# A perceiver block on one core: the context is turned by 32x32 block transposes of VectorE, from loads onto partition quadrants, instead of by TensorE

## The chip, the cores and the metric

The kernel runs on one core of one Trainium2 chip. The engines are named as the profile names them: PE (TensorE, with PEld for its weight loads), DVE (VectorE), ACT (ScalarE), POOL (GpSimd) and SP (SyncE, which here only issues DMAs). The metric is device time in microseconds (us) of one execution; the median of several runs is compared.

## The reference

One perceiver layer on x [32, 32, 1024], with a context of [32, 257, 1024], all in float32. There are 32 batches, 32 query heads and 8 key and value heads of 32 columns.

```python
def reference(x, ctx_4096, Wq, Wk, Wv, Wo, eta, gate_w, expert_w):
    # cross attention: queries from the normalized x, keys and values from the context
    q = (layernorm(x) @ Wq)          # 32 heads of 32
    k, v = ctx_4096 @ Wk, ctx_4096 @ Wv   # 8 heads of 32, each for 4 query heads
    probs = softmax(q k^T / sqrt(32))     # over the 257 rows of the context
    x = x + (probs v) @ Wo
    # attention of the rows of a batch over each other
    y = layernorm(x); logits = y y^T
    x = x + eta * softmax(max(logits) - logits) @ y + y
    # two of eight experts for each row
    n = layernorm(x); w_e = softmax over the top two of n @ gate_w
    x = x + sum_e w_e * (n @ expert_w[e])
    return x
```

The order of the 257 context rows doesn't matter to the result, as long as keys and values have the same order.

## The kernel before

Every product in full precision is made of three passes of rounded operands (`PASSES`): each float32 operand is split into a high part (a conversion on ACT) and a low part (the difference, on DVE), and high x high, high x low and low x high are summed in PSUM. Engines are programmed separately, each with its own list of instructions in a fixed order, and wait for each other by semaphores. `attend` is the first part of the kernel; a second function, `finish`, follows with the output projection, the row attention and the experts. The change touches `attend` alone (and shared names).

**Start (some 115 us).** x is normalized, turned on PE and multiplied by Wq in four groups; the q of each group are stored to a scratch in DRAM. Wk and Wv (`wkv_raw`) are loaded and split. The last row of each batch's context (row 256, `cl`, 32 rows in one tile) is treated by itself.

**The loop.** There are B + 2 = 34 steps of NG = 8 slots. In step b the PE computes, interleaved slot by slot:
- `project(b, s)`: in slots 0 and 1 the second half of the keys of batch b, in slots 2 to 5 its values, in slots 6 and 7 the first half of the keys of batch b + 1. Each slot has twelve matmuls of 256 columns, in two halves;
- at the beginning of slot s the scores of one key head of batch b - 1 (line 856), from the tiles qcat and kcat. DVE takes the maximum (line 635), ACT the exponential (line 487), DVE normalizes (`normalize`, lines 625 and 627);
- `turn_prob`: the probabilities of an earlier slot are turned on PE (line 767) and copied from PSUM to pT by DVE or ACT (line 273; `turned_by_scalar` says which are ACT's). One PSUM tile serves all turns, so a turn waits for the copy of the one before;
- in slot 2 `times_values` (line 786): the product of probabilities and values of batch b - 2;
- `turn_context` (line 711): in slots 1, 3, 5 and 7 four 128x128 transposes of the context of the next batch. A tile of 128 partitions holds rows 2p and 2p + 1 of the context in partition p, all 1024 columns. The result, two chunks of 128 columns by 256 rows, comes to one of two PSUM banks (`cT_ps`), from which ACT writes the high part (`context_high`, line 442) and DVE the low part (`context_low`, line 569).

**The way of the keys.** When the keys of batch b are complete (slot 1 of step b), ACT and DVE split them into kT (lines 493 and 650, in slot 2), POOL adds the last row's key, and SP stores the two parts to a scratch in DRAM (`k_scratch`, line 337). Once these have landed, SP loads them back in four DMAs, each to 32 partitions, as the stacked tile kcat (line 343). Slot 0 of step b + 1 waits for kcat. This is also the order of the SP queue: per step first the load of a context (line 319, two batches ahead, two buffers), then the two stores, then the four loads of kcat. In the last step with keys, four loads of Wo stand ahead of these.

```python
sp.wait_ge(cT_done, 4 * b + 4)
sp.dma_start(cx[:, b % 2, :, :].rearrange("p a n -> p (a n)"), context_rows(context, b + 2)).then_inc(cx_loaded[b % 2], 16)
```

The program of `attend` that the change touches:

Of the kernel before, what the change touches and what calls it, by code (L numbers as in the profile page):

```python
# [20 lines left out]
P = 128  # L21
B = 32
# [13 lines left out]
PASSES = ((0, 0), (0, 1), (1, 0))  # L36

# [17 lines left out]
class Shared:  # L55


    def __init__(self, nc, ctx):
# [7 lines left out]
        self.cx = self.at("cx", STAGE, [P, 2, 2, D])  # L66
# [15 lines left out]
        self.cx_loaded = [sem("cx_loaded0"), sem("cx_loaded1")]  # L82
# [62 lines left out]
def context_rows(context, b):  # L145
    return context[b:b + 1, 0:2 * P, :].rearrange("o (p a) n -> p (o a n)", a=2)
# [12 lines left out]
def turned_by_scalar(a):  # L159
    return (1, 3, 4, 6, 7) if a == B - 1 else (1, 4, 7)  # L160
# [12 lines left out]
def attend(nc, sh, x, wq, wk, wv, wo, context, q_dram, k_dram, vlast_dram):  # L173
# [4 lines left out]
    with ExitStack() as ctx:  # L178
# [27 lines left out]
        cl = sh.at("cl", extra + 48 * KB, [B, D])  # L206
        cT = [sh.at("cT_" + part, LOW0 + i * half, [P, 2, KC, 2 * P], F32R) for i, part in enumerate("hl")]
# [21 lines left out]
        cT_ps, k_ps, v_ps, s_ps = banks[0:2], banks[2], banks[3], banks[4:6]  # L229
# [21 lines left out]
        cT_done, cT_h_ready, cT_l_ready = sem("cT_done"), sem("cT_h_ready"), sem("cT_l_ready")  # L251
# [24 lines left out]
        def _(sp):  # L276
# [10 lines left out]

            load_x(0)
# [18 lines left out]
            for b in range(2):  # L307
                sp.dma_start(cx[:, b, :, :].rearrange("p a n -> p (a n)"), context_rows(context, b)).then_inc(cx_loaded[b], 16)
# [15 lines left out]
            for b in range(B):  # L324
# [8 lines left out]
                load_context(b)  # L333
# [16 lines left out]
            sp.wait_ge(cT_done, 4 * B)  # L350
# [58 lines left out]
        def _(act):  # L409
# [14 lines left out]
            def wkv_high(*chunks):  # L424
                for n in range(2):
                    act.wait_ge(wkv_loaded[n], 16)
                for c in chunks:
                    act.activation(wkv[0][:, c, :], wkv_raw[:, c, :], ACT.Copy).then_inc(wkv_h_ready, 1)
# [43 lines left out]
            for m in range(4):  # L472
                context_high(0, m)
            context_high(1, 0)
            act.wait_ge(pads_ready, 4)

            for b in range(STEPS):
                project, next_one, heads, rest = stage(b)
                par = b % 2
                for s in range(NG):  # L480
                    if next_one and s in (2, 4, 6):
                        context_high(b + 1, s // 2)
                    if s == 0 and 1 <= b and next_one:
                        context_high(b + 1, 0)
# [34 lines left out]
                    if (b, s) == (B - 2, 7):  # L519
                        act.wait_ge(cT_done, 4 * B)  # L520
# [6 lines left out]
        def _(dve):  # L527
# [38 lines left out]
            def context_low(b, m):  # L566
                dve.wait_ge(cT_h_ready, 4 * b + m + 1)
                high = cT[0][:, b % 2, 2 * m:2 * m + 2, :].rearrange("p a n -> p (a n)").bitcast(F32)
                dve.tensor_tensor(cT[1][:, b % 2, 2 * m:2 * m + 2, :].rearrange("p a n -> p (a n)"), cT_ps[m % 2][:, :],
                                  high, ALU.subtract).then_inc(cT_l_ready, 1)  # L570
# [47 lines left out]
            for m in range(4):  # L618
                context_low(0, m)
            context_low(1, 0)  # L620
# [8 lines left out]
            for b in range(STEPS):  # L629
                project, next_one, heads, rest = stage(b)  # L630
                par = b % 2
                for s in range(NG):
# [3 lines left out]
                    if next_one and s in (2, 4, 6):  # L636
# [1161 lines left out]
```

## Time and profile before

| | |
|---|---|
| median of 3 runs | 1073.28 us (1070.55 to 1075.49) |
| span of the profiled execution, first to last instruction | 1067.7 us |
| the median's distance from that span | 5.6 us |
| busy in the span: PE, DVE, ACT, POOL | 1043.5, 634.3, 477.1, 238.8 us |
| the loop of 34 steps | from about 122 to 697 us |
| context transposes on PE | 512, line 711 |
| DMAs of the loop, KB each, median us to landing | context 1024 KB, 7.1; kT_h store 258 KB, 2.4; kT_l store 258 KB, 2.6; kcat load 258 KB, 4.2; qcat load 128 KB, 3.1 |

The profiled execution's own time outside its span isn't recorded, so the span stands for it. Matmuls are pipelined: a matmul's duration in a timeline is longer than the time until the next one starts, and the start times tell the pace. On DVE and ACT an instruction may start shortly before the record of the one before it ends. In a timeline the bracket at the end of a line gives the engine's idle time before the instruction and what released it. A wait of PE for a DMA alone appears there as "issue".

### The profile page before, as it was taken

What the parts mean: (1) busy time and instruction counts of PE and PEld (TensorE: products, weight loads), DVE (VectorE), ACT (ScalarE), POOL (GpSimd) and SP (SyncE); (2) the same over time, 40 slices, a digit from 0 to 9 for tenths busy, and PEclk for the clock granted to TensorE, in tenths of its full rate; (3) what the DMA queues carried; (4) which work ended last, traced back from release to release, by engine and by line L of the source; (5) the groups of instructions that cost most, each with busy time, mean ns of one, the idle gap of its engine ahead of it and who ended that gap; (6) DMA issues with size and microseconds to landing.
All of it is one profiled execution on the core that took longest, in us unless ns stands there. A gap on an engine that the chain in (4) does not pass through costs nothing.

```text
span 1067.7 us, 25475 instructions
## 1 busy us (share of the span) xinstructions
PE 1043.5 (98%) x9059; PEld 955.9 (90%) x9060; DVE 634.3 (59%) x1665; ACT 477.1 (45%) x1129; POOL 238.8 (22%) x413
## 2 busy tenths in 40 slices
PE   9999999999999999999999999799999899999996
PEld 9999999999999999999999999677777688888885
DVE  6641266666666666666666667768888444454220
ACT  4321255555555555545555556532325154554331
POOL 2000212121212121212121211045354323222332
PEclk9999999999999999999999999999999999999998
DMA  9424577565656666565657666365438697577332
GB/s 340 148 80 143 185 244 205 161 198 168 192 171 188 179 181 181 179 184 175 189 172 199 227 170 196 104 225 97 105 92 250 150 338 235 145 257 248 81 77 38
DMA packets 78572, 189.47 MB, mean 177 GB/s; under 512 B 16480, under 2 KB 27104, under 8 KB 74368
## 3 DMA queue, kind: packets, MB, share of 16 engines
q1 hardware_dynamic: 64096, 154.15, 46.5%
q0 software_dynamic: 14368, 33.88, 13.1%
q8 instruction: 69, 1.13, 0.5%
q14 instruction: 39, 0.32, 0.1%
HBM read 148.66 MB, written 44.56 MB: 181 GB/s over the span
## 4 chain that ended last, share of the span: by engine, by line
PE 92%; DMA 2%; DVE 2%; issue 1%; POOL 1%; ACT 0%; POOLq 0%; SPq 0%; DVEq 0%; ACTq 0%
PE bank L1751 18%; PE bank L728 17%; PE bank L719 17%; PE bank L680 9%; PE bank L1589 8%; PE bank L767 6%; PE bank L711 5%; PE bank L786 4%; PE bank L856 3%; PE bank L1657 1%; DMA out_x<-x 1%; PE bank L1623 1%; PE bank L756 1%; PE bank L1666 1%; PE bank L1601 1%
## 5 line engine op out<-in xcount | busy, mean ns | idle before, releaser
L487 ACT ACTIVATE prob<-bank,nmax 128x257 f32<-128x257 f32 x256 | 121.8, 476 | 237.8 <-DVE nmax L635 237.8
L635 DVE TENSOR_REDUCE nmax<-bank 128x1 f32<-128x257 f32 x256 | 108.8, 425 | 153.9 <-PE bank L856 153.8
L728 PE MATMUL bank<-wkv_h,cT_h 128*128 128x256 f32 x512 | 154.5, 302 | 0.0
L719 PE MATMUL bank<-cT_h,wkv_h 128*128 128x256 f32 x512 | 154.3, 301 | 0.0
L728 PE MATMUL bank<-wkv_h,cT_l 128*128 128x256 f32 x512 | 144.6, 282 | 0.0
L719 PE MATMUL bank<-cT_h,wkv_l 128*128 128x256 f32 x512 | 144.3, 282 | 0.0
L728 PE MATMUL bank<-wkv_l,cT_h 128*128 128x256 f32 x512 | 144.1, 282 | 0.0
L719 PE MATMUL bank<-cT_l,wkv_h 128*128 128x256 f32 x512 | 144.0, 281 | 0.0
L382 POOL DMA_DIRECT2D qcat<-q_scratch x128 | 70.2, 555 | 271.5 <-PE bank L856 268.4
L1751 PE MATMUL bank<-w_h,rows_h 128*128 x272 | 108.7, 400 | 0.0
L1751 PE MATMUL bank<-w_l,rows_h 128*128 x272 | 107.3, 394 | 0.0
L1751 PE MATMUL bank<-w_h,rows_l 128*128 x272 | 107.3, 394 | 0.0
L767 PE MATMUL bank<-ident,prob 128*128 128x128 f32 x512 | 99.6, 276 | 3.6 <-DVE pT L273 1.9
L1484 DVE TENSOR_TENSOR rows_l<-bank,rows_h 128x512 fp32r<-128x512 f32 x42 | 26.9, 682 | 121.5 <-ACT rows_h L1280 121.5
L627 DVE TENSOR_SCALAR prob<-prob,rsums 128x257 f32<-128x257 f32 x256 | 92.0, 359 | 9.1
L728 PEld LDWEIGHTS bank<-wkv_h,cT_h 128*128 128x128 f32 x512 | 97.3, 190 | 0.0
L719 PEld LDWEIGHTS bank<-cT_l,wkv_h 128*128 128x128 f32 x512 | 97.2, 190 | 0.0
L728 PEld LDWEIGHTS bank<-wkv_l,cT_h 128*128 128x128 f32 x512 | 97.2, 190 | 0.0
L719 PEld LDWEIGHTS bank<-cT_h,wkv_h 128*128 128x128 f32 x512 | 96.9, 189 | 0.0
L719 PEld LDWEIGHTS bank<-cT_h,wkv_l 128*128 128x128 f32 x512 | 96.8, 189 | 0.0
L728 PEld LDWEIGHTS bank<-wkv_h,cT_l 128*128 128x128 f32 x512 | 96.7, 189 | 0.0
L442 ACT ACTIVATE cT_h<-bank 128x512 fp32r<-128x512 f32 x128 | 76.6, 599 | 36.9 <-PE bank L711 36.9
(223 smaller groups left out, 2387.2 us busy)
## 6 DMA issues: line engine op xcount, KB each, us to landing
kcat<-k_scratch SPq DMA_DIRECT2D x128, 258.0 KB, 4.2
cx<-in_context SPq DMA_DIRECT2D x32, 1024.0 KB, 7.1
raw<-in_expert_w SPq DMA_DIRECT2D x48, 512.0 KB, 7.0
qcat<-q_scratch POOLq DMA_DIRECT2D x128, 128.0 KB, 3.1
k_scratch<-kT_h SPq DMA_DIRECT2D x32, 258.0 KB, 2.4
k_scratch<-kT_l SPq DMA_DIRECT2D x32, 258.0 KB, 2.6
x_in<-in_x SPq DMA_DIRECT2D x16, 512.0 KB, 7.5
expert_raw<-in_expert_w SPq DMA_DIRECT2D x16, 512.0 KB, 7.7
```

The costliest lines, as they stand in the source:

```text
L382: pool.dma_start(qcat[c * DH:(c + 1) * DH, par, :, :].rearrange("d (g j) n -> d g (j n)", g=4).bitcast(F32), q_dram[c // 2, b].rearrange(" ...
L442: act.activation(cT[0][:, b % 2, 2 * m:2 * m + 2, :].rearrange("p a n -> p (a n)"), cT_ps[m % 2][:, :], ACT.Copy).then_inc(cT_h_ready, 1)
L487: act.activation(prob[1 - par][:, s, 0:SK], s_ps[s % 2][:, 0:SK], ACT.Exp, bias=nmax[:, 1 - par, s:s + 1], accum_out=sums[:, 1 - par, s:s ...
L627: dve.tensor_scalar(prob[a % 2][:, i, 0:SK], prob[a % 2][:, i, 0:SK], rsums[:, i:i + 1], None, ALU.mult).then_inc(prob_ready, 1)
L635: dve.reduce_max(nmax[:, 1 - par, s:s + 1], s_ps[s % 2][:, 0:SK], AXX, negate=True).then_inc(max_done, 1)
L680: o = pe.matmul(q_ps(UNITS * g + u)[:, m % 2 * GT:(m % 2 + 1) * GT], wq_s[w][:, k, m * P:(m + 1) * P], xT[g % 2][t][:, k, :], start=(m % 2 ...
L711: o = pe.transpose(cT_ps[m % 2][:, n * P:(n + 1) * P], cx[:, b % 2, a, k * P:(k + 1) * P], ident[:, :])
L719: o = pe.matmul(k_ps[:, j * 256:(j + 1) * 256], wkv[w][:, k, j * P:(j + 1) * P], cT[t][:, b % 2, k, :], start=(j == 0 and k == 0 and n == ...
L728: o = pe.matmul(v_ps[:, a * KV:(a + 1) * KV], cT[t][:, b % 2, k, a * P:(a + 1) * P], wkv[w][:, k, KV:2 * KV], start=(a == 0 and k == 0 and ...
L767: o = pe.transpose(turn_ps[:, c * P:(c + 1) * P], prob[a % 2][:, i, c * P:(c + 1) * P], ident[:, :])
L1589: o = pe.matmul(o_ps[h][:, :], ot[a][:, t % 2, k, :], wo_s[b][k][:, h * 512:(h + 1) * 512], start=(k == 0 and m == 0), stop=(k == KC - 1 a ...
L1751: o = pe.matmul(y_ps[par][h][:, :], gT[a][:, par, k * P:(k + 1) * P], w[b][:, bass.ds(slot_at + (k * D + h * 512), 512)], start=(k == 0 an ...
```

## The change

The context of a batch is loaded by four DMAs. The one for quarter i takes columns 256 i to 256 i + 255 of all 256 rows to partitions 32 i to 32 i + 31; partition t of a quadrant receives rows 8t to 8t + 7, in runs of 1 KB. There is one buffer `cx` of 8 KB a partition in place of two, and one semaphore. DVE turns it with two instructions (`turn_context`, now on DVE), each of 8 x 4 blocks of 32x32, 1024 columns wide, into an SBUF tile `cxT`. ACT and DVE make the high and low parts from `cxT` in two pieces of 1024 columns instead of four of 512 from PSUM. The order of the inner dimension becomes one where partition 32 i + d of chunk k is column 256 i + 32 k + d, so Wk, Wv and `cl` are loaded in that order, by four DMAs each. The PSUM banks `cT_ps` and the transposes on PE go. In the loop DVE turns the context of batch b + 1 in slots 0 and 2 of step b and takes its low parts in slots 3 and 5; ACT makes the high parts in slots 1 and 3. `turned_by_scalar` gives ACT five of the eight copies of pT in every batch. On SP, the load of context b waits until context b - 1 has been turned; it keeps its place ahead of the stores of keys. Context 1 is loaded only after context 0 has been turned.

```diff
-        self.cx = self.at("cx", STAGE, [P, 2, 2, D])
+        self.cx = self.at("cx", STAGE, [P, P * 2 // BLK, QD])
...
-def context_rows(context, b):
-    return context[b:b + 1, 0:2 * P, :].rearrange("o (p a) n -> p (o a n)", a=2)
+def context_rows(context, b, i):
+
+    return context[b, 0:2 * P, i * QD:(i + 1) * QD].rearrange("(t a) n -> t a n", t=BLK)
+
+
+def quadrant(i):
+    return slice(i * BLK, (i + 1) * BLK)
+
+
+def weight_rows(w, i):
+
+    return w[i * QD:(i + 1) * QD, :].rearrange("(c d) n -> d c n", d=BLK)
...
 def turned_by_scalar(a):
-    return (1, 3, 4, 6, 7) if a == B - 1 else (1, 4, 7)
+    return (1, 3, 4, 6, 7)
...
+        cxT = sh.at("cxT", STAGE + 8 * KB, [P, KC, 2 * P])
...
+            def load_context(b):
+                if b >= 1:
+                    sp.wait_ge(cxT_ready, 2 * b)
+                for i in range(QU):
+                    sp.dma_start(cx[quadrant(i), :, :], context_rows(context, b, i)).then_inc(cx_loaded, 16)
+
...
-            sp.dma_start(cl[:, :], context[:, 2 * P, :]).then_inc(cl_loaded, 16)
+            for i in range(QU):
+                sp.dma_start(cl[:, :].rearrange("b (k i d) -> b k i d", i=QU, d=BLK)[:, :, i, :],
+                             context[:, 2 * P, i * QD:(i + 1) * QD].rearrange("b (k d) -> b k d", d=BLK)).then_inc(cl_loaded, 16)
             for n, w in enumerate((wk, wv)):
-                sp.dma_start(wkv_raw[:, :, n * KV:(n + 1) * KV], w.rearrange("(c p) n -> p c n", p=P)).then_inc(wkv_loaded[n], 16)
+                for i in range(QU):
+                    sp.dma_start(wkv_raw[quadrant(i), :, n * KV:(n + 1) * KV], weight_rows(w, i)).then_inc(wkv_loaded[n], 16)
...
-            for b in range(2):
-                sp.dma_start(cx[:, b, :, :].rearrange("p a n -> p (a n)"), context_rows(context, b)).then_inc(cx_loaded[b], 16)
+            load_context(0)
...
             store_q(2)
-
-            def load_context(b):
-                if b + 2 < B:
-                    sp.wait_ge(cT_done, 4 * b + 4)
-                    sp.dma_start(cx[:, b % 2, :, :].rearrange("p a n -> p (a n)"), context_rows(context, b + 2)).then_inc(cx_loaded[b % 2], 16)
+            load_context(1)
...
-                load_context(b)
+                if b + 2 < B:
+                    load_context(b + 2)
                 sp.wait_ge(klast_ready, 2 * b + 2)
...
-            def context_high(b, m):
+            def context_high(b, h):
                 if b >= 2:
                     act.wait_ge(v_done, b - 1)
-                act.wait_ge(cT_done, 4 * b + m + 1)
-                act.activation(cT[0][:, b % 2, 2 * m:2 * m + 2, :].rearrange("p a n -> p (a n)"), cT_ps[m % 2][:, :], ACT.Copy).then_inc(cT_h_ready, 1)
+                act.wait_ge(cxT_ready, 2 * b + h + 1)
+                act.activation(cT[0][:, b % 2, 4 * h:4 * h + 4, :], cxT[:, 4 * h:4 * h + 4, :], ACT.Copy).then_inc(cT_h_ready, 1)
...
-                    if next_one and s in (2, 4, 6):
+                    if next_one and s in (1, 3):
                         context_high(b + 1, s // 2)
-                    if s == 0 and 1 <= b and next_one:
-                        context_high(b + 1, 0)
...
+            def turn_context(b, h):
+
+                if h == 0:
+                    dve.wait_ge(cx_loaded, 16 * QU * (b + 1))
+                if b >= 1:
+                    dve.wait_ge(cT_l_ready, 2 * b + h - 1)
+                dve.transpose(cxT[:, 4 * h:4 * h + 4, :].rearrange("p k (a t) -> p a k t", t=BLK),
+                              cx[:, :, h * QD // 2:(h + 1) * QD // 2].rearrange("p a (k d) -> p a k d", d=BLK)).then_inc(cxT_ready, 1)
+
+            def context_low(b, h):
+                dve.wait_ge(cT_h_ready, 2 * b + h + 1)
+                dve.tensor_tensor(cT[1][:, b % 2, 4 * h:4 * h + 4, :], cxT[:, 4 * h:4 * h + 4, :],
+                                  cT[0][:, b % 2, 4 * h:4 * h + 4, :].bitcast(F32), ALU.subtract).then_inc(cT_l_ready, 1)
...
-                    if next_one and s in (2, 4, 6):
-                        context_low(b + 1, s // 2)
-                    if s == 0 and 1 <= b and next_one:
-                        context_low(b + 1, 0)
+                    if next_one and s in (0, 2):
+                        turn_context(b + 1, s // 2)
+                    if next_one and s in (3, 5):
+                        context_low(b + 1, s // 4)
...
-            def turn_context(b, m):
-                if m == 0:
-                    pe.wait_ge(cx_loaded[b % 2], 16 * (b // 2) + 16)
-                if 4 * b + m >= 2:
-                    pe.wait_ge(cT_l_ready, 4 * b + m - 1)
-                for k in range(2 * m, 2 * m + 2):
-                    for a in range(2):
-                        n = (k % 2) * 2 + a
-                        o = pe.transpose(cT_ps[m % 2][:, n * P:(n + 1) * P], cx[:, b % 2, a, k * P:(k + 1) * P], ident[:, :])
-                o.then_inc(cT_done, 1)
-
...
-                    if s in (1, 3, 5) and next_one:
-                        turn_context(b + 1, s // 2 + 1)
-                    if s == 7 and b + 2 < B:
-                        turn_context(b + 2, 0)
```

## Rows read from the trace of the kernel before

**Rows 1.** The page's first line.

```profile
span 1067.7 us, 25475 instructions
```

**Rows 2.** Windows of two steps: length, busy time by engine, clock, DMA share, GB/s.

```profile
417.98:435.58 17.60, 17.60 (x189) 17.25 (x193) 11.77 (x35) 9.20 (x28) 3.01 (x7) 1.00 0.61 182
435.58:453.14 17.56, 17.56 (x189) 17.20 (x193) 11.75 (x35) 9.18 (x28) 3.02 (x7) 1.00 0.64 183
```

**Rows 3.** Timeline of PE, the scores that begin slots 0, 2, 3, 4, 5.

```profile
448.07 0.28 PE L856 MATMUL bank<-kcat,qcat 128*128 128x258 f32 x1
...
452.15 0.28 PE L856 MATMUL bank<-kcat,qcat 128*128 128x258 f32 x1
...
455.51 0.28 PE L856 MATMUL bank<-kcat,qcat 128*128 128x258 f32 x1
...
457.71 0.28 PE L856 MATMUL bank<-kcat,qcat 128*128 128x258 f32 x1
...
459.48 0.28 PE L856 MATMUL bank<-kcat,qcat 128*128 128x258 f32 x1
```

**Rows 4.** Groups of DVE instructions by line and form: busy us, mean ns.

```profile
L569 DVE TENSOR_TENSOR cT_l<-bank,cT_h 128x512 fp32r<-128x512 f32 x128 | 87.0, 681 | 10.1 <-ACT cT_h L442 10.1
...
L273 DVE COPY pT<-bank 128x256 f32<-128x256 f32 x158 | 66.6, 421 | 15.6 <-PE bank L767 9.9
...
L1565 DVE TENSOR_TENSOR w_l<-raw,w_h 128x1024 f32 x48 | 55.7, 1222 | 17.3 <-ACT w_h L1328 17.3
...
L625 DVE RECIPROCAL rsums<-sums 128x1 f32<-128x1 f32 x256 | 39.2, 153 | 0.0
...
L1456 DVE STREAM_TRANSPOSE probT<-prob 32x32 f32<-32x32 f32 x32 | 6.5, 203 | 4.4 <-ACT prob L1259 4.1
```

**Rows 5.** Timelines of DVE and of ACT in slot 2 of that step.

```profile
452.47 0.43 DVE L635 TENSOR_REDUCE nmax<-bank 128x1 f32<-128x257 f32 x1 [1.42 <-PE bank L856]
...
453.40 0.59 ACT L493 ACTIVATE kT_h<-bank 128x512 fp32r<-128x512 f32 x1
```

**Rows 6.** Timeline of the SP queue over two steps: issues and their durations.

```profile
436.50 0.34 SPq L337 DMA_DIRECT2D k_scratch<-kT_h  x1
...
440.50 0.43 SPq L343 DMA_DIRECT2D kcat<-k_scratch  x1
...
454.06 0.34 SPq L337 DMA_DIRECT2D k_scratch<-kT_h  x1
...
456.61 1.74 SPq L343 DMA_DIRECT2D kcat<-k_scratch  x4
461.17 0.35 SPq L319 DMA_DIRECT2D cx<-in_context  x1
```

**Rows 7.** DMAs: us to landing of kcat's fourth load, issued at 457.92 and 440.50.

```profile
kcat<-k_scratch SPq DMA_DIRECT2D x1, 258.0 KB, 5.1
...
kcat<-k_scratch SPq DMA_DIRECT2D x1, 258.0 KB, 5.7
```

**Rows 8.** End of the loop: SP queue, landing of the store at 664.32, PE timeline.

```profile
655.27 2.96 SPq L322 DMA_DIRECT2D wo_raw<-in_wo  x4
664.32 0.33 SPq L337 DMA_DIRECT2D k_scratch<-kT_h  x1
...
k_scratch<-kT_h SPq DMA_DIRECT2D x1, 258.0 KB, 5.5
...
677.50 0.36 PE L856 MATMUL bank<-kcat,qcat 128*128 128x258 f32 x1 [2.70 <-issue]
```

**Rows 9.** DMA rates: kcat's loads (457.5:462.0); wk, wv (21.9:28.2, 40 slices).

```profile
DMA packets 567, 1.05 MB, mean 234 GB/s; under 512 B 57, under 2 KB 57, under 8 KB 567
...
GB/s 351 345 351 345 364 351 338 358 332 358 351 345 351 345 351 345 358 338 364 338 351 397 403 429 423 429 442 403 416 429 416 371 234 156 130 130 104 52 52 26
```

**Rows 10.** Timelines where context work and scores begin, on DVE and PE.

```profile
114.24 1.28 DVE L569 TENSOR_TENSOR cT_l<-bank,cT_h 128x512 fp32r<-128x512 f32 x2
...
132.85 0.36 PE L856 MATMUL bank<-kcat,qcat 128*128 128x258 f32 x1
```

More of the change, by code:

```diff
@@ L36 @@
 PASSES = ((0, 0), (0, 1), (1, 0))
+QU, BLK = 4, 32
+QD = D // QU
 SLOT = KC * D
@@ L81, in __init__ @@
         self.block = ctx.enter_context(nc.Block(no_gpsimd_drain=True))
-        self.cx_loaded = [sem("cx_loaded0"), sem("cx_loaded1")]
+        self.cx_loaded = sem("cx_loaded")
 def wait_apart(eng, sem, value, passed):
@@ L228, in attend @@
         clT_ps, klT_ps, kvl_ps = banks[0][:, 0:KC * B], banks[0][:, KC * B:KC * B + 2 * B], banks[1][:, 0:P]
-        cT_ps, k_ps, v_ps, s_ps = banks[0:2], banks[2], banks[3], banks[4:6]
+        k_ps, v_ps, s_ps = banks[2], banks[3], banks[4:6]
         turn_ps, last_ps = banks[6][:, 0:2 * P], banks[6][0:NG, 2 * P:3 * P]
@@ L250, in attend @@
         wo_h_ready, wo_l_ready = sem("wo_h_ready"), sem("wo_l_ready")
-        cT_done, cT_h_ready, cT_l_ready = sem("cT_done"), sem("cT_h_ready"), sem("cT_l_ready")
+        cxT_ready, cT_h_ready, cT_l_ready = sem("cxT_ready"), sem("cT_h_ready"), sem("cT_l_ready")
         k_done, kT_h_ready, kT_l_ready, klast_ready = sem("k_done"), sem("kT_h_ready"), sem("kT_l_ready"), sem("klast_ready")
@@ L349, in _ @@
             load_wo(KC - 1)
-            sp.wait_ge(cT_done, 4 * B)
+            sp.wait_ge(cxT_ready, 2 * B)
             for t in range(2):
@@ L425, in wkv_high @@
                 for n in range(2):
-                    act.wait_ge(wkv_loaded[n], 16)
+                    act.wait_ge(wkv_loaded[n], 16 * QU)
                 for c in chunks:
@@ L471, in _ @@
             q_high(3, 2, 3)
-            for m in range(4):
-                context_high(0, m)
-            context_high(1, 0)
+            for h in range(2):
+                context_high(0, h)
             act.wait_ge(pads_ready, 4)
@@ L519, in _ @@
                     if (b, s) == (B - 2, 7):
-                        act.wait_ge(cT_done, 4 * B)
+                        act.wait_ge(cT_l_ready, 2 * B)
                         act.activation(sh.ot_first[0][:, :, :], oT[:, 0, :, :], ACT.Copy).then_inc(sh.ot_h_ready, 1)
@@ L617, in _ @@
             q_low(3, 2, 3)
-            for m in range(4):
-                context_low(0, m)
-            context_low(1, 0)
+            for h in range(2):
+                turn_context(0, h)
+            for h in range(2):
+                context_low(0, h)
             def normalize(a, i):
@@ L742, in project @@
                     if first:
-                        pe.wait_ge(cT_l_ready, 4 * (b + 1) + 2 * (s - 6) + 2)
+                        pe.wait_ge(cT_l_ready, 2 * (b + 1) + s - 5)
                         if s == 6 and b >= 0:
@@ L751, in first_product @@
                     pe.wait_ge(sh.ot_l_ready, 1)
-                    pe.wait_ge(cT_l_ready, 4 * B)
                 pe.wait_ge(wo_l_ready, k + 1)
@@ L815, in _ @@
             queries(2, 2, 3)
-            pe.wait_ge(cl_loaded, 16)
+            pe.wait_ge(cl_loaded, 16 * QU)
             pe.wait_ge(xT_l_ready, 2 * NT)
@@ L823, in _ @@
             for n in range(2):
-                pe.wait_ge(wkv_loaded[n], 16)
+                pe.wait_ge(wkv_loaded[n], 16 * QU)
             for k in range(KC):
@@ L834, in _ @@
             pe.wait_ge(kl_l_ready, 1)
-            for m in range(4):
-                turn_context(0, m)
             pe.wait_ge(q_l_ready, 8 * NQ)
             pe.wait_ge(wkv_l_ready, KC)
-            pe.wait_ge(cT_l_ready, 2)
+            pe.wait_ge(cT_l_ready, 1)
             for first in (True, False):
                 keys(0, 0, first)
-            pe.wait_ge(cT_l_ready, 4)
-            turn_context(1, 0)
+            pe.wait_ge(cT_l_ready, 2)
             for first in (True, False):
```

5 lines of the change are left out of this document (removed).

## The prediction, made before the result was known

> **What bounds the kernel now.** I read the page for the span, then the windows of two middle steps of the attention loop, then the timelines of PE, DVE, ACT and SP over one step, and last the DMA issues with their landing times. The span is 1067.7 us [rows 1]. A step of the loop takes 17.58 us (mean of 17.56 and 17.60), and PE is busy for all of it at granted clock 1.00, while DVE is busy for 11.75 us [rows 2]. So in a step only PE ends anything: what leaves PE is a gain, as long as nothing else then arrives later than PE does. The reader is to see in the PE timeline that a slot with four context transposes lasts 2.20 us (455.51 to 457.71) and the one after it, without them, 1.77 us [rows 3].
>
> The thing that could arrive later is the stacked keys. kT is stored to k_scratch by SP, loaded back as kcat by four DMAs, and the scores of the next step's slot 0 wait for it. From the first store's issue to the last landing I count, in one step, 454.06 to 457.92 + 5.1 = 463.02 (the fourth load starts 1.74 - 0.43 = 1.31 us after the first), thus 8.96 us; in the step before, 436.50 to 440.50 + 5.7 = 446.20, thus 9.70 [rows 6, 7]. I take the mean, 9.33 us. Slot 0 is at 448.07 and a period later at 465.65 [rows 3], so the keys are now ready 1.9 to 2.6 us early. The SP queue is empty of other work when the stores go: the context load was issued at 461.17, after the key loads and 10.5 us before the next store [rows 6].
>
> **The change, part by part.**
>
> *PE.* 16 transposes leave each step, in four groups of 2.20 - 1.77 = 0.43 us [rows 3]: 1.72 us, so PE's own work comes to 17.58 - 1.72 = 15.86 us.
>
> *DVE.* Per step four subtractions of 0.68 us go, and two of 1024 columns come, for which I take 1.22 us from w_l, the same operation on the same shape. Two copies of pT (0.42 us) move to ACT [rows 4]. The two block transposes come on top. The trace has this operation only at 32 columns: 203 ns [rows 4]. The lower bound for 1024 columns is the subtraction of that width, 1.22 us. The upper bounds are the slope from the 128x1 reciprocal (153 ns) to 203 ns, 1.6 ns a column, thus 1.8 us, and 32 times 203 ns = 6.5 us, which would pay the fixed part 32 times over. I take 1.22. DVE's sum is 11.75 - 2.72 - 0.84 + 2.44 + 2.44 = 13.1 us of 15.86, so DVE alone doesn't bound the step. In slot order nothing runs over by enough: slot 2, which has a reduction, a transpose, a normalization, kT_l and a copy, is the one lengthened by the product with V (452.15 to 455.51, 3.36 us [rows 3]). If that cover were gone, a copy that comes late holds the next turn of probabilities on PE.
> The Trainium skill, Vector Engine (DVE) Microarchitecture Reference, The reshape front-end and per-opcode configuration, says that the transpose mode is pipelined to sustain one element per cycle per lane; by it the cost would lie at the lower bound, by the slope it would be 0.58 us more and the total some 17 us more.
>
> *ACT.* Two conversions of 1024 columns for four of 512 and two more copies: under 1 us a step, beside PE.
>
> *The loads and the SP queue.* This is the part that decides. The context buffer is single now. The load of context b+2 waits until context b+1 has been turned for the second time, which DVE does in slot 2 of step b. SP issues this load ahead of the stores of kT(b). Behind SP's wait stand the stores, the key loads, and through them PE's scores. Counted from slot 0 of a step:
> - slots 0 and 1 take 452.15 - 448.07 = 4.08 us, less one group of transposes: 3.65 [rows 3];
> - the reduction begins 0.32 us after slot 2's score and takes 0.43 [rows 3, 5], the transpose 1.22, and SP follows a releaser by 0.07 us (kT_h on ACT ends at 453.40 + 0.59, its store is issued at 454.06 [rows 5, 6]): 5.69 us;
> - four issues at 0.35 [rows 6] put the store at 7.09 us, where it was at 454.06 - 448.07 = 5.99;
> - but its bytes stand in the queue behind 1.05 MB. How long those take the trace doesn't show for this shape. Bounds: the key loads, also four DMAs onto 32 partitions each and of the same bytes, move at 234 GB/s, which makes 4.48 us; the wk and wv loads, in 1 KB runs like the new ones but onto 128 partitions, move at about 350, which makes 3.0 us [rows 9]. The key loads are the nearer row, since they share the destination: I take 4.48.
>
> So the keys land 5.69 + 4.48 + 9.33 = 19.50 us after slot 0 (the start-up of the first load and of the store cancel). That exceeds PE's 15.86, so the step becomes 19.50 us and PE waits 3.6 us for keys in each. The cycle closes on itself: the next turn again starts from slot 0.
> The Trainium skill, SBUF — State Buffer, Door 1: The DMA port swizzle, says that 32 partitions reach 8 of the 16 ports and gives 189 GB/s for a transfer of 1 MiB. By that figure the load would take 5.5 us, an estimate, and the total would grow by about 32 us; the trace's 234 GB/s is somewhat better than this.
>
> That a store waits behind loads, and PE behind it, the trace shows already, at the end of the loop: four loads of wo (issued from 655.27) stand ahead of the last kT stores (664.32), the first of these lands after 5.5 us, where the median of all is 2.4, and PE waits 2.70 us at 677.50, 13.2 us after the store and not 9.3 [rows 8].
>
> *The start.* DVE comes to context work at 114.24 [rows 10]. Two turns end at 116.68. Only then may context 1 be loaded, where before it had come together with context 0: 116.75 + 6.41 (456.61 to 463.02, the same bytes in four narrow loads [rows 6, 7]) = 123.16. Its turns end at 125.60, context 2 goes ahead of the first stores, and the keys are there at 125.67 + 4.48 + 9.33 = 139.48, where the first score ran at 132.85 [rows 10]: +6.6 us. The narrow loads of wk, wv and of the last context rows come a few microseconds later in the first 30 us; they are used tens of microseconds after that, and I cost them at nothing.
>
> *The sum.* 29 steps carry a load and hand over to another with keys to wait for: 29 x (19.50 - 17.58) = +55.7. The start +6.6. Step 30 has no load ahead of its stores and loses its transposes: -1.7. Together +60.6 us, on 1067.7: 1128.3. The median of the runs is 1073.28, 5.6 us more than the span; with that, 1134 us. With x for the time that the load holds the queue, the sum is 30x - 73.8.
>
> **The rivals.**
>
> *Faster: the store doesn't wait.* If the stores overtook the loads, the keys would land 7.09 + 9.33 = 16.42 us after slot 0; 29 x -1.16, +3.5 at the start and -1.7 make -32: about 1042 us. If the reload were also quicker, PE's 15.86 would be the floor, 1022 us. The place is the SP queue between context load and kT store. It decides at x = 2.46 us, which 1.05 MB only keep at 426 GB/s. Against it: the late store behind wo [rows 8], and neither shape in rows 9 gets there. Chance 0.12.
>
> *No change.* The load moves at or above the pace of wk and wv (x = 3.0: +16 us, 1089) and the store-and-load path is at its shorter 8.96 (29 x -0.37 = -11): some 1078 us. Chance 0.05 for within 0.5%.
>
> *DVE bound.* At 6.5 us a transpose, two of them and the rest of slots 0 to 2 end the second turn at about 15.3 us and the step would be over 29 us: some 1400 us. For it only the absence of a wide row speaks. Chance 0.03; the slope's 1.8 us is inside the forecast, at +17.
>
> *Worse contention.* The qcat loads (four of 128 KB a step) would now fall on the key loads rather than on the context load. If they add all of their bytes at the same pace, 2.2 us a step, 1199 us. Chance 0.08 for most of it.
>
> *The clock.* PE now idles in every step. Nothing in the loop shows this, the two windows being full at 1.00; I leave it in the tail.
>
> **How the numbers follow.** Forecast (PE waits for keys, 17.9 to 21 us a step) 0.72, its own range 1087 to 1175. About 0.5% (5 us) is what a measurement tells from no change. Slower 0.83 (forecast, contention, DVE), same 0.05, faster 0.12. The range 1078 to 1180 leaves out the faster case and the far end of the slower ones.
>
> **What would show it.** Right: a middle step near 19.5 us, with one gap of some 3 us before slot 0's score (L856 before), put down to the key loads; kT stores landing in 5 us or more; PE's clock unchanged; DVE near 13 us a step; a transpose near 1.2 us. Wrong: steps of 16 us with full PE (the stores did not wait), gaps before the turns of probabilities (DVE was late), or DVE waiting for context.

## The result and the profile after

The changed kernel takes 1315.03 us (median of 4 runs, 1309.41 to 1318.38) against 1073.83 us before (4 runs): a ratio of 1.226, 95% interval 1.221 to 1.230. It is slower, as forecast, but by 241 us where +61 was forecast. The profiled execution has a span of 1307.8 us, 240.1 more than [rows 1].

The page of the kernel after, its span, engines, slices, PE's score group (idle time before it and its releaser at the end) and DMA issues (KB each, median us to landing):

```profile
span 1307.8 us, 24432 instructions
...
PE 1056.2 (81%) x8547; PEld 962.5 (74%) x8548; DVE 674.5 (52%) x1603; ACT 490.4 (37%) x1127; POOL 237.6 (18%) x413
...
PE   9998557776775776677577667759899989999997
...
PEclk9999787887888788788778878879999999999999
...
L865 PE MATMUL bank<-kcat,qcat 128*128 128x258 f32 x256 | 83.9, 328 | 222.4 <-issue 211.4
...
kcat<-k_scratch SPq DMA_DIRECT2D x128, 258.0 KB, 4.9
cx<-in_context SPq DMA_DIRECT2D x128, 256.0 KB, 4.8
...
qcat<-q_scratch POOLq DMA_DIRECT2D x128, 128.0 KB, 5.9
k_scratch<-kT_h SPq DMA_DIRECT2D x32, 258.0 KB, 6.1
```

Three things stand in these lines. PE stands idle for 222.4 us ahead of scores. The granted clock is below full through most of the loop (the 7s and 8s), where both windows of [rows 2] have 1.00. And every DMA on the way of the keys lands later than before: the kT_h store after 6.1 us (2.4 before), kcat after 4.9 (4.2), qcat after 5.9 (3.1).

One middle step, in PE's timeline: slot 0 of two steps, and the matmuls that show the clock.

```profile
577.58 0.55 PE L865 MATMUL bank<-kcat,qcat 128*128 128x258 f32 x1 [6.82 <-issue]
577.93 0.41 PE L732 MATMUL bank<-cT_h,wkv_h 128*128 128x256 f32 x1
578.15 0.41 PE L732 MATMUL bank<-cT_l,wkv_h 128*128 128x256 f32 x1
...
581.94 0.28 PE L732 MATMUL bank<-cT_l,wkv_h 128*128 128x256 f32 x1
582.05 0.28 PE L732 MATMUL bank<-cT_h,wkv_l 128*128 128x256 f32 x1
...
583.22 0.28 PE L865 MATMUL bank<-kcat,qcat 128*128 128x258 f32 x1
...
602.70 0.55 PE L865 MATMUL bank<-kcat,qcat 128*128 128x258 f32 x1 [7.14 <-issue]
```

The same step in windows (columns as in [rows 2]): the whole step, the wait ahead of it, slots 0 and 1, slot 2.

```profile
577.58:602.70 25.12, 17.97 (x169) 17.45 (x170) 12.99 (x32) 9.64 (x27) 3.02 (x7) 0.84 0.52 127
570.80:577.58 6.78, 0.00 (x0) 0.03 (x1) 0.00 (x0) 0.00 (x0) 1.10 (x4) 0.81 0.94 213
577.58:583.22 5.64, 5.64 (x32) 5.62 (x32) 2.83 (x7) 2.92 (x8) 0.00 (x0) 0.62 0.00 0
583.22:586.59 3.37, 3.37 (x65) 3.04 (x64) 2.99 (x6) 2.18 (x5) 0.53 (x1) 1.00 0.04 7
```

A step takes 25.12 us against 17.58 [rows 2]. After the wait the matmuls of 256 columns start 0.21 to 0.22 us apart, after 581.9 only 0.11 to 0.12 apart: PE comes out of the wait at the lower level, 1.2 GHz. Slots 0 and 1 have a mean granted clock of 0.62 and take 5.64 us, where 3.65 was forecast. Slot 2, at 1.00, takes 3.37, as before (3.36, [rows 3]).

The timeline of the SP queue in that step, and POOL's load of qcat:

```profile
585.14 3.22 SPq L305 DMA_DIRECT2D cx<-in_context  x4
588.46 0.54 SPq L355 DMA_DIRECT2D k_scratch<-kT_h  x1
589.05 0.43 SPq L355 DMA_DIRECT2D k_scratch<-kT_l  x1
593.99 1.76 SPq L361 DMA_DIRECT2D kcat<-k_scratch  x4
```

```profile
594.22 2.19 POOL L400 DMA_DIRECT2D qcat<-q_scratch  x4 [7.71 <-PE bank L865]
```

The first key load leaves 5.53 us after the first store; before, it was 2.55 (454.06 to 456.61, [rows 6]). And qcat (issued from 594.22) is loaded in the same microseconds as kcat.

DVE's groups, by form, of the transposes and low parts:

```profile
L587 DVE STREAM_TRANSPOSE cxT<-cx 128x1024 f32<-128x1024 f32 x64 | 78.8, 1233 | 8.8 <-DMA cx<-in_context 8.8
L592 DVE TENSOR_TENSOR cT_l<-cxT,cT_h 128x1024 fp32r<-128x1024 f32 x64 | 77.6, 1216 | 0.0
```

A transpose takes 1.233 us (1.22 forecast), and DVE is busy 12.99 us in a step (13.1 forecast). In the loop the transposes never wait for context: their one wait, 8.8 us, is for context 1 at the start.

**The forecast step in three legs.** The forecast's 19.50 us can be cut at two issues of SP: from slot 0 to the first context load, 5.69; from there to the first kcat load, the 4.48 of the queue and the 2.62 from store to load (2.55 and, one step earlier, 439.19 - 436.50 = 2.69; [rows 6] show the stores and the later load), 7.10; from there to the next slot 0, the rest of the 9.33, 6.71. The table has these legs in each kernel, from the timelines of SP and PE, as means over 25 middle steps (the 4th to the 28th with keys), in us. E1 to E10 are the experiments below; the legs of E1, E5 and E10 aren't shown, as no load stands ahead of the stores there.

| | slot 0 to context load | to kcat load | to next slot 0 | step |
|---|---|---|---|---|
| forecast | 5.69 | 7.10 | 6.71 | 19.50 |
| after | 7.71 | 8.85 | 8.78 | 25.34 |
| E2, PE kept busy | 5.89 | 8.72 | 8.90 | 23.50 |
| E3, qcat later | 7.75 | 8.76 | 6.57 | 23.08 |
| E4, one wide load | 7.65 | 7.75 | 8.01 | 23.40 |
| E7, four wide loads | 7.63 | 7.79 | 7.97 | 23.39 |
| E8, E2 and E3 | 5.64 | 8.71 | 6.73 | 21.09 |
| E9, E2, E3 and E4 | 5.65 | 7.90 | 6.78 | 20.33 |
| E6, before, load moved | 6.79 | 7.67 | 7.23 | 21.70 |

So each leg was too short in the forecast: by 2.02, 1.75 and 2.07 us, 5.84 together.

### The profile page after: what moved, and what is told of

Its sections match the earlier page's. It is cut to its first block, busy times and chain, and to the rows that moved or that the text cites. A ratio compares the mean times of both kernels' runs of the same rounds, so it can differ in the third digit from the quotient of the medians.

```text
span 1307.8 us, 24432 instructions
## 1 busy us (share of the span) xinstructions
PE 1056.2 (81%) x8547; PEld 962.5 (74%) x8548; DVE 674.5 (52%) x1603; ACT 490.4 (37%) x1127; POOL 237.6 (18%) x413
## 4 chain that ended last, share of the span: by engine, by line
PE 76%; issue 17%; DMA 4%; DVE 2%; POOL 0%; SPq 0%; ACT 0%; POOLq 0%; DVEq 0%; ACTq 0%
PE bank L732 17%; PE bank L1756 14%; PE bank L741 13%; PE bank L704 7%; PE bank L1594 6%; PE bank L779 5%; PE bank L798 4%; PE bank L865 3%; PE bank L1662 1%; DMA out_x<-x 1%; PE bank L1628 1%; PE bank L768 1%; DMA cx<-in_context 1%; PE bank L1671 1%; PE bank L1606 1%
## 5 line engine op out<-in xcount | busy, mean ns | idle before, releaser
L659 DVE TENSOR_REDUCE nmax<-bank 128x1 f32<-128x257 f32 x256 | 108.3, 423 | 369.1 <-PE bank L865 368.9
L865 PE MATMUL bank<-kcat,qcat 128*128 128x258 f32 x256 | 83.9, 328 | 222.4 <-issue 211.4
L865 PEld LDWEIGHTS bank<-kcat,qcat 128*128 128x128 f32 x256 | 54.9, 214 | 228.3 <-issue 228.1
L732 PE MATMUL bank<-cT_h,wkv_h 128*128 128x256 f32 x512 | 179.5, 350 | 6.5 <-DVE cT_l L592 6.5
L732 PE MATMUL bank<-cT_l,wkv_h 128*128 128x256 f32 x512 | 165.7, 324 | 0.0
L732 PE MATMUL bank<-cT_h,wkv_l 128*128 128x256 f32 x512 | 164.6, 321 | 0.0
L732 PEld LDWEIGHTS bank<-cT_h,wkv_h 128*128 128x128 f32 x512 | 122.7, 240 | 8.2 <-issue 5.2
L732 PEld LDWEIGHTS bank<-cT_l,wkv_h 128*128 128x128 f32 x512 | 121.3, 237 | 0.0
L732 PEld LDWEIGHTS bank<-cT_h,wkv_l 128*128 128x128 f32 x512 | 119.5, 233 | 0.0
L779 PE MATMUL bank<-ident,prob 128*128 128x128 f32 x512 | 109.4, 298 | 4.2 <-DVE pT L286 2.5
L1756 PE MATMUL bank<-w_h,rows_h 128*128 x272 | 108.7, 400 | 0.0
```

Of the source, the lines that this page charges most:

```text
L659: dve.reduce_max(nmax[:, 1 - par, s:s + 1], s_ps[s % 2][:, 0:SK], AXX, negate=True).then_inc(max_done, 1)
L732: o = pe.matmul(k_ps[:, j * 256:(j + 1) * 256], wkv[w][:, k, j * P:(j + 1) * P], cT[t][:, b % 2, k, :], start=(j == 0 and k == 0 and n == ...
L779: o = pe.transpose(turn_ps[:, c * P:(c + 1) * P], prob[a % 2][:, i, c * P:(c + 1) * P], ident[:, :])
L865: pe.matmul(s_ps[s % 2][:, 0:SKP], qcat[:, (b - 1) % 2, cat_index(s), :], kcat[(b - 1) % 2][:, cat_index(s), :], start=True, stop=True).th ...
L1756: o = pe.matmul(y_ps[par][h][:, :], gT[a][:, par, k * P:(k + 1) * P], w[b][:, bass.ds(slot_at + (k * D + h * 512), 512)], start=(k == 0 an ...
```

## The experiments

The theory after the result: the context load ahead of the key stores makes the step a cycle through slot 0, as forecast, and three of its terms are larger: PE's clock after the wait, the hold of the queue, and qcat beside kcat. The rivals: the transposes themselves (DVE's new order) make the step longer; or one of the three terms carries all of the excess and the others follow from it. E1 to E4 ran beside a median of 1071.03 us for the kernel before, E5 to E7 beside 1069.49, E8 to E10 beside 1069.33.

**E1: the context load behind the key loads** (e1_after_kcat). The buffer stays single.

```diff
-                if b + 2 < B:
-                    load_context(b + 2)
                 sp.wait_ge(klast_ready, 2 * b + 2)
...
                     store_q(3)
+                if b + 2 < B:
+                    load_context(b + 2)
```

> The load of context b+2 is moved on SP from ahead of the stores of kT(b) to behind the four loads of kcat(b); nothing else changes. Theory A (the stores and with them the next scores wait behind the context load in SP's queue): the gap of some 7 us before slot 0's score goes, kT stores land in about 2.5 us again; in its place DVE waits for the context in slot 0, because the single buffer is now filled late, and PE waits for probabilities in slot 1; a step of 18 to 19 us, 1090 to 1130 us in all. Rival B (DVE's longer instructions hold PE): the order on SP is no matter, 24.7 us a step, 1315. Rival C (the DMA engines as a whole have become slower with the narrow loads): no more than a few per cent better, over 1270.

Measured 1156.43 us, ratio 1.080 (1.078 to 1.082). The kT_h store lands after 2.5 us again, and PE's idle time ahead of scores falls from 222.4 to 5.7 us. The step is 20.07 us and the total over the 1130 of the upper end, though far from what the two rivals gave (1315; over 1270). Its timelines of DVE and of PE show the wait that comes in its place:

```profile
549.89 1.25 DVE L587 STREAM_TRANSPOSE cxT<-cx 128x1024 f32<-128x1024 f32 x1 [3.92 <-DMA cx<-in_context]
```

```profile
551.62 0.65 PE L779 MATMUL bank<-ident,prob 128*128 128x128 f32 x2 [3.64 <-DVE prob L651]
552.07 0.42 PE L781 MATMUL bank<-ident,prob 128*8 128x128 f32 x1
552.14 0.56 PE L732 MATMUL bank<-cT_h,wkv_h 128*128 128x256 f32 x1
552.50 0.41 PE L732 MATMUL bank<-cT_l,wkv_h 128*128 128x256 f32 x1
552.71 0.41 PE L732 MATMUL bank<-cT_h,wkv_l 128*128 128x256 f32 x1
```

The single buffer now comes too late: the transpose waits for its context, the normalization behind it on DVE is late, and PE waits for probabilities, after which its matmuls of 256 columns start 0.21 us apart, at 1.2 GHz, again. The order alone is worth 159 us; it moves the wait and doesn't end it.

**E2: PE kept busy ahead of slot 0** (e2_busy50). 50 transposes of the identity into a bank that nothing reads then, in front of slot 0's wait in the steps of the loop. They add work and take none away.

```diff
                         if s == 0:
+                            if 2 <= b <= B - 2:
+                                for _ in range(50):
+                                    pe.transpose(banks[0][:, 0:P], ident[:, :], ident[:, :])
                             pe.wait_ge(qcat_loaded
```

> 50 idle transposes of the identity are put on PE ahead of the wait for kcat in slot 0 of steps 2 to 30, so that PE works through most of its wait. Theory A with the clock as its second term (after a 7 us gap PE runs at 1.2 GHz and slots 0 and 1 take 5.64 us in place of 3.65, and they stand in the cycle ahead of the next turn): the clock is 1.0 again, the step shrinks by 1.5 to 2 us to about 22.8, 1255 to 1275 us in all, although PE does more. If slots 0 and 1 are long for another reason: no change or slower by the added work, 1315 or more.

Measured 1257.28 us, ratio 1.173 (1.168 to 1.177), as expected. PE's timeline, the dummy work and the scores of slots 0 and 2, and the window of slots 0 and 1:

```profile
561.07 5.62 PE L863 MATMUL bank<-ident 128*128 128x128 f32 x50
...
568.27 0.36 PE L868 MATMUL bank<-kcat,qcat 128*128 128x258 f32 x1 [1.58 <-issue]
...
571.98 0.28 PE L868 MATMUL bank<-kcat,qcat 128*128 128x258 f32 x1
```

```profile
568.27:571.98 3.71, 3.71 (x32) 3.69 (x33) 2.73 (x7) 2.54 (x7) 0.00 (x0) 1.00 0.02 4
```

Slots 0 and 1 take 3.71 us at a granted clock of 1.00, where the forecast had 3.65. The first leg alone shrinks, by 1.82 us, and the run is 58 us faster with more work on PE. So the lower clock after the wait is a cost within the cycle.

**E3: qcat loaded after kcat** (e3_qlate). POOL's load of the next queries waits for the keys' landing, so the two no longer run together.

```diff
                     pool.wait_ge(s_done, NG * (b - 1))
+                    pool.wait_ge(kcat_loaded[1 - par], 64 * ((b - 1) // 2) + 64)
```

> POOL issues the loads of qcat only when the kcat of the step before has landed, so that the two no longer run at the same time (they have a whole step of slack). Theory A with contention as its third term: the four kcat loads take about 6.5 us from first issue to last landing in place of about 8, a step shrinks by 1 to 1.5 us, 1270 to 1290 us. If qcat is not in the way: 1315.

Measured 1241.64 us, ratio 1.159 (1.157 to 1.161), better than expected. The page's DMA issues:

```profile
kcat<-k_scratch SPq DMA_DIRECT2D x128, 258.0 KB, 4.2
...
qcat<-q_scratch POOLq DMA_DIRECT2D x128, 128.0 KB, 2.7
```

The third leg alone shrinks, from 8.78 to 6.57 us; the forecast had 6.71. Both loads land sooner when one follows the other, though qcat now starts later.

**E4 and E7: the context onto all partitions** (e4_wide1, e7_wide4). One DMA of 1024 KB, or four of 256 KB, in the same runs of 1 KB, each spread over 128 partitions. The rows and columns of the context lie in another arrangement in these two and in E9, so other values are multiplied there, and fewer expert products are run at the end. The group of these products in E4, to be set beside the same group after (x272, 108.7 us):

```profile
L1755 PE MATMUL bank<-w_h,rows_h 128*128 x240 | 96.0, 400 | 0.0
```

From the last slot 0 to the end of the span E4 takes 369.1 us (851.44 to 1220.5), the kernel after 391.5 (916.34 to 1307.8). The total times of these three kernels therefore don't tell the load's price. Their steps do.

```diff
-                for i in range(QU):
-                    sp.dma_start(cx[quadrant(i), :, :], context_rows(context, b, i)).then_inc(cx_loaded, 16)
+                sp.dma_start(cx[:, :, :], context[b, 0:2 * P, :].rearrange("r (i n) -> (r i) n", n=QD).rearrange("(m p) n -> p m n", p=P)).then_inc(cx_loaded, 16)
```

> The context is loaded by one DMA onto 128 partitions, in the same 1 KB runs and the same bytes, in place of four onto 32 partitions each; the rows come in another arrangement, so the context that is multiplied is another one. Theory A with narrowness and issue as its fourth term (four issues take 3.3 us, and the loads move at about 230 GB/s): one issue of about 0.6 us, some 350 GB/s, kT's stores are issued 2.7 us earlier and the first kcat load comes 3 us sooner after the context's issue; a step of 21 to 22 us, or less if the shorter gap also spares the clock, 1180 to 1235 us. If runs of 1 KB are what is slow: 1290 or more.

> As the wide load of one DMA, in four DMAs: each onto all 128 partitions with a quarter of the columns, so the number of issues and the runs of 1 KB are those of the change and only the width is not; the context that is multiplied comes in another arrangement. If width is what counts: near the one wide load, 1200 to 1240. If the number of issues counts as much: 1260 to 1300.

Measured 1217.8 us (ratio 1.136, 1.133 to 1.139) and 1234.91 us (1.158, 1.152 to 1.163). The SP queue of E4:

```profile
591.44 0.40 SPq L304 DMA_DIRECT2D cx<-in_context  x1
591.93 0.53 SPq L354 DMA_DIRECT2D k_scratch<-kT_h  x1
...
599.22 2.11 SPq L360 DMA_DIRECT2D kcat<-k_scratch  x4
```

The steps are 23.40 and 23.39 us and the second legs 7.75 and 7.79, the same in both, though SP spends 0.51 us from the context load to the store in E4 and 2.71 in E7 (means of the same 25 steps). So the number of issues costs nothing in these two wide loads: they run beside the transfer. The spread over partitions is worth 1.1 us in the second leg. The leg stays 0.7 above the forecast's 7.10, wide as the load is, and the step of E4 is longer than the 21 to 22 us that were expected. The third leg is 0.8 us shorter too. There the qcat loads start 1.3 us after the first key load, where they start 0.2 us after it in the kernel after (means of the 25 steps), so that less of them falls on the keys; with qcat out of the way, the wide load doesn't change that leg (E8 and E9 below).

**E6: the old kernel with the load moved** (e6_before_late_load). The kernel before, transposes on PE and two buffers, with its one context load put directly ahead of the stores.

```diff
-                load_context(b)
                 sp.wait_ge(klast_ready, 2 * b + 2)
+                sp.wait_ge(kT_h_ready, b + 1)
+                load_context(b)
```

> The kernel before, with transposes on PE as they were; only the load of a context is held back on SP until kT_h is ready, so that it stands directly ahead of the stores of keys, as in the changed kernel. Theory A: the one wide load of 1.05 MB holds the queue some 3 us, the keys come 6.0 + 3 + 9.3 = 18.3 us or more after slot 0 and PE waits for them in every step; with the clock's share 18.5 to 21 us a step, 1095 to 1170 us. Rival B (the transposes on DVE are the cause): 1071.

Measured 1200.06 us, ratio 1.119 (1.115 to 1.124), above the upper end of what was expected. The SP queue, and PE at slot 0 of the same step:

```profile
598.06 0.35 SPq L319 DMA_DIRECT2D cx<-in_context  x1
598.45 0.43 SPq L338 DMA_DIRECT2D k_scratch<-kT_h  x1
...
605.73 1.75 SPq L344 DMA_DIRECT2D kcat<-k_scratch  x4
```

```profile
590.50 0.56 PE L857 MATMUL bank<-kcat,qcat 128*128 128x258 f32 x1 [5.74 <-issue]
```

Not a single block transpose runs on context here, and still PE waits 5.74 us for keys. So the place in the queue alone makes a kernel slower. That the transposes' new engine doesn't, E5 shows below. The miss is the hold: a wide load of 1.05 MB was expected to hold the store for some 3 us, and the leg of 7.67 us makes it 7.67 - 2.62 = 5.05.

**E8 and E9: the terms together** (e8_busy_qlate, e9_busy_qlate_wide1). E2 with 40 dummy transposes and E3; then with 32 and the wide load of E4 as well.

```diff
+                                for _ in range(40):
+                                    pe.transpose(banks[0][:, 0:P], ident[:, :], ident[:, :])
...
+                    pool.wait_ge(kcat_loaded[1 - par], 64 * ((b - 1) // 2) + 64)
```

> The change with two of the three missing terms taken out together: 40 idle transposes on PE ahead of slot 0's wait, and the loads of qcat held back until kcat has landed. If the two terms add (57 and 73 us when taken out singly): 1175 to 1200 us, a step of about 21 us, near the 19.5 of the forecast and the rest in the time from the context's issue to kcat's first issue (8.85 in place of 7.1). If one already held the other (the shorter gap spares the clock): 1220 to 1245.

> As the run with both, and the context in one DMA onto 128 partitions (another arrangement of its rows, so another context is multiplied); 32 idle transposes. If the narrow loads with their four issues are the third term: another 1.2 to 1.6 us a step less, 1130 to 1160 us. If the wide load only helped by a shorter gap and so by the clock: 1180 or more.

Measured 1183.78 us (ratio 1.107, 1.104 to 1.110) and 1131.3 us (1.057, 1.054 to 1.060). E8 gains 131.3 us over the kernel after, E2 and E3 alone 57.8 and 73.4: they add up to within the 4.5 us by which the median of the kernel before itself differed between these comparisons (1069.33 to 1073.83). The legs of E8 are the forecast's, 5.64 and 6.73, apart from the queue's, 8.71. E9's total falls on the forecast, but partly by the shorter end (370.2 us from its last slot 0, 763.4, to the end of its span, 1133.6): its step is 20.33, 0.83 above the forecast's and 0.76 under that of E8, where 1.2 to 1.6 less was expected. PE's and SP's timelines of E9:

```profile
566.15 0.36 PE L868 MATMUL bank<-kcat,qcat 128*128 128x258 f32 x1 [1.12 <-issue]
...
587.15 0.36 PE L868 MATMUL bank<-kcat,qcat 128*128 128x258 f32 x1 [1.47 <-issue]
```

```profile
571.79 0.40 SPq L304 DMA_DIRECT2D cx<-in_context  x1
572.28 0.53 SPq L354 DMA_DIRECT2D k_scratch<-kT_h  x1
...
580.50 1.74 SPq L360 DMA_DIRECT2D kcat<-k_scratch  x4
```

In this step the legs are 5.64, 8.71 (7.90 in the mean) and 6.65 us. The first and third are the forecast's; what is left over is in the queue.

**E5 and E10: two buffers** (e5_two_buffers, e10_two_buffers_early). The second buffer lies where a chunk of Wo was, which is loaded after the last turn; each buffer has its semaphore, and the load, three batches ahead, stands behind the key loads. E10 also turns context 0 earlier at the start.

```diff
-                if b + 2 < B:
-                    load_context(b + 2)
                 sp.wait_ge(klast_ready, 2 * b + 2)
...
+                if b + 3 < B:
+                    load_context(b + 3)
...
-                if b >= 1:
-                    sp.wait_ge(cxT_ready, 2 * b)
+                if b >= 2:
+                    sp.wait_ge(cxT_ready, 2 * b - 2)
```

> The change with a second context buffer (8 KB a partition in the place of a piece of Wo that is loaded later) and the load of context b+3 issued behind kcat(b), so that no load stands ahead of a store and none is needed before a step has passed; the turns on DVE stay. Theory A: nothing then waits for keys or context, PE's own 15.86 us set the step, 1020 to 1035 us, faster than the kernel before. Rival B (DVE's 1024-column instructions hold PE): a step of 17 us or more with waits of PE for probabilities or scores, over 1060.

> The version with two buffers; DVE turns context 0 before its last subtractions of q, while PE still works on queries, and not after them. PE's idle 5.07 us before the first keys shrinks by some 2.4 us, with the clock's share 2 to 5 us in all: 1025 to 1028 us, faster than the kernel before by 4%. If the start is bound by something else: 1030.

Measured 1029.71 us (ratio 0.963, 0.961 to 0.965) and 1031.67 (0.965, 0.963 to 0.967). A middle step of E5 in windows, and where its PE still waits, at the start:

```profile
430.00:445.80 15.80, 15.80 (x169) 15.28 (x168) 12.88 (x32) 9.24 (x27) 3.02 (x7) 1.00 0.86 198
```

```profile
117.81 0.55 PE L737 MATMUL bank<-cT_h,wkv_h 128*128 128x256 f32 x1 [5.07 <-DVE cT_l L597]
```

PE is full for all of 15.80 us at clock 1.00, with DVE at 12.88. The block transposes do take time off the step when the context comes in time, 1.7 us (a mean of 15.91 over the 25 middle steps, against 17.58); this version beats the kernel before by 3.7% and the kernel after by 22% (1029.71 / 1315.03). E10 cut the wait at the start and gained nothing. PE and DVE there:

```profile
115.70 0.55 PE L737 MATMUL bank<-cT_h,wkv_h 128*128 128x256 f32 x1 [2.98 <-DVE cT_l L597]
```

```profile
122.92 2.37 DVE L592 STREAM_TRANSPOSE cxT<-cx 128x1024 f32<-128x1024 f32 x2 [6.23 <-DMA cx<-in_context]
```

PE's wait fell from 5.07 to 2.98 us, but the turn of context 1 then waits 6.23 us for its load, so that the start still ends with the second context. That was a miss.

## Why the prediction was right in kind and wrong in size

**Right.** The sign, the place and the mechanism: the load of the single buffer ahead of the stores, the stores behind its bytes, PE waiting ahead of slot 0, the cycle closing through slot 0. E1, E5 and E6 show it from three sides: load behind the keys, two buffers, and the old kernel with the load moved. The terms of DVE (1.233 us a transpose, 12.99 us a step) and of PE (15.80 us in E5's step and 15.91 in its mean, against 15.86) held, and so did the gain of the last step: the last two together take 34.31 us (882.03 to 916.34), 1.73 less than before (641.46 to 677.50), where 1.7 was forecast. The reading that a transpose of 1024 columns costs no more than a subtraction of that width held to 1%. The Trainium skill, Vector Engine (DVE) Microarchitecture Reference, The reshape front-end and per-opcode configuration, says that the transpose mode sustains one element per cycle per lane; the trace agrees in that the transpose takes what the subtraction of the same width takes (1233 and 1216 ns).

The step that failed is the sum of 19.50 us for the cycle: all three of its legs were too short, for three separate reasons.

**Wrong: the clock.** The forecast said of it "I leave it in the tail", since the two windows it read were full at 1.00. But the forecast itself put an idle stretch of 3.6 us into each step, and the term "slots 0 and 1 take 4.08 us, less one group of transposes: 3.65" was taken at a clock of 1.00, which PE doesn't have after its waits here. Measured 5.64 in the step shown, at 0.62; the first leg is 2.02 us longer, and E2 gives 1.82 of it back. As the leg lies within the cycle, it is paid 29 times. The old loop gave no sign of it: after the wait of 2.70 us at its end [rows 8] the granted clock stayed at 1.00.

```profile
677.50:681.50 4.00, 4.00 (x25) 3.24 (x29) 3.02 (x8) 2.49 (x7) 0.00 (x0) 1.00 0.51 205
```

The Trainium skill, TensorE: Matmul & The Clock Gate, HAM oscillation — how this bites in real kernels, describes just such a loop, in which a wait for a transfer lets the clock fall ahead of every tile; the trace agrees with it, and it should have been among the rivals.

**Wrong: the hold of the queue.** "I take 4.48": measured, 8.85 - 2.62 = 6.23 us. The narrow key loads were taken as the nearest row, at 234 GB/s. In this measure the context load came to 1.05 MB / 6.23 us = 168 GB/s, and even onto 128 partitions (E4) to 1.05 / (7.75 - 2.62) = 205, below both rows of [rows 9]. The measure holds the start of the load too, which the forecast let cancel against the store's.

The packet records of the traces tell the two apart, since a packet of the context has 1024 bytes here and one of a key store 2064. In the means of the 25 steps the context's packets begin 1.36 us after the load's first issue and end at 7.01: 5.65 us, 186 GB/s. A store's begin 0.84 us after its issue when the queue is empty (before). The 5.65 and the 0.52 between the two starts make 6.17 of the 6.23. Onto 128 partitions (E4) the packets take 4.85 us, 216 GB/s, and the starts differ by 0.22: 5.07 of 5.13. So width explains 1.1 us of the 1.75 (E4, E7); of the other 0.65, by this account, 0.37 are bytes slower than the forecast's 4.48 and 0.22 the starts that don't cancel. It is an account by first and last packets alone: the stores' begin at 5.60, beside the load's last ones, and for E7 it gives 5.57 where 5.17 was measured.

The issues, 2.78 us in place of the forecast's 1.40, explain none that can be seen. Runs of 1 KB aren't the cause: the packets of E6's one wide load, of 8192 bytes, take 4.88 us, as long as E4's. Why even the wide loads stay under the 350 of wk and wv is open. The prediction set its estimate of 5.5 us, worked out from a figure of the Trainium skill (SBUF — State Buffer, Door 1: The DMA port swizzle), aside for the row's 4.48; the measured 6.23 is beyond both and nearer to that estimate. That doesn't prove the page's reason, as the load onto 128 partitions came to 5.13 in the same measure.

**Wrong: the way of the keys.** "9.33", taken from steps in which qcat was loaded at other times. The third leg is 8.78 us and not 6.71; E3 gives back 2.21. This is the rival "worse contention", which said up to 2.2 us a step and had a chance of 0.08. Its size was right and its chance too low: the prediction already knew that the qcat loads would move onto the key loads, as they begin when slot 7's scores are done.

**The start.** First scores at 146.68, not 139.48. Context 1 is turned at 127.69, after the wait of 8.8 us; its turns end at 130.06 where 125.60 was forecast, and the stores and keys then have the longer legs. Its load, issued at 116.54, takes some 11 us where 6.41 was forecast; POOL issues eight qcat loads from 113.62 to 118.55, in the same microseconds. That they are the cause wasn't tested.

**The sum.** Span against span, in us: start +13.8 (146.68 - 132.85; forecast +6.6), 29 steps of 25.36 against 17.54 +226.7 (forecast +55.7), the last two steps -1.7 (as forecast), after the loop +1.3 (391.5 against 390.2): +240.1. Of the excess in the steps, 171 us, the three legs make 29 x 5.84 = 169. E2, E3 and E8 show that the first and the third are separate and add.

**The rivals.** That the store doesn't wait is refuted by its landing, 6.1 us; DVE bound, by the 1.233 us. The range, to 1180, had room for 46 us over the 1134, 1.6 us a step. Each of the three extra costs is larger than that by itself (2.02, 1.75 and 2.07 us), and as all three lie in the same cycle, they add up.

## What to carry to other kernels

When a forecast puts an idle stretch on PE into every turn of a loop, price the work that follows at the lower clock, inside the cycle, and not as a tail. With a single buffer the refill has to wait until its content has been used, and so does all that is issued behind it on the same queue: look at what that is, and at what else starts at the new time. Put the refill behind the transfers that the next step waits for and pay for it with a second buffer; the place without the buffer moved the wait (E1, 1156 us), two buffers without the place made the old kernel slow (E6, 1200), both together gave 1030 us (E5).

## What the runs showed of the hardware

- After waits of 3.6 us (E1, for probabilities) and of 6.8 us (after, for keys) PE's matmuls of 256 columns first start 0.21 us apart and not 0.12. 5.6 us of dummy transposes in the wait removed this (E2: granted clock 1.00 in slots 0 and 1, not 0.62), and the kernel became 58 us faster with them.
- A store of 258 KB right behind 1.05 MB of loads in the SP queue lands after 6.1 us (median, after), 7.1 (E4, E6) and 5.0 (E7), against 2.4 with the queue empty (before). Counted from the load's first issue that is 8.8 us behind four narrow loads and 7.6 to 7.7 behind one or four wide ones (means of 25 steps).
- Loads of two queues in the same microseconds both land later: kcat 4.9 and qcat 5.9 us after issue when together (after), 4.2 and 2.7 one after the other (E3). The step is 2.3 us shorter one after the other.
- A block transpose of 128x1024 float32 on DVE takes 1.233 us, a subtraction of that width 1.216 (after).
